# A squared scale moved from score mask and key copies to the value copies

## The edit

The squares are computed between the two key multiplications instead of behind the query multiplications. The value copies become four copies with `key_scale`, in place of two without, and wait for the squares. The key copies become two without scale, in place of four with it. The score mask becomes one multiplication of 128x512, in place of four of 128x128 that also applied the scale.

```diff
 def copy_v(i, j):
                 for m, buf in enumerate((pair[2], pair[3])):
                     act.wait_ge(v_mm, 2 * own(i, j, -1) + m + 1)
-                    act.activation(v_sb[:, j, 2 * m:2 * m + 2, :], buf[:, :, 0:DX], ACT.Copy).then_inc(v_done, 1)
+                    if m == 0:
+                        act.wait_ge(scale_done, own(i, j))
+                    for c in (2 * m, 2 * m + 1):
+                        ins = act.activation(v_sb[:, j, c, :], buf[:, c % 2, 0:DX], ACT.Copy, scale=key_scale[:, j, c:c + 1])
+                    ins.then_inc(v_done, 1)
 def copy_kt(i, j):
                 wait(act, dz_mm, states_through(i, j, -1))
-                act.wait_ge(scale_done, own(i, j))
-                for c in range(TILES):
-                    if c % 2 == 0:
-                        act.wait_ge(kt_mm, 2 * own(i, j, -1) + c // 2 + 1)
-                    ins = act.activation(kt_sb[:, c, :], pair[2][:, c // 2, (c % 2) * D:(c % 2) * D + D], ACT.Copy,
-                                         scale=key_scale[:, j, c:c + 1])
-                    if c % 2:
-                        ins.then_inc(kt_done, 1)
+                copy_banks(lambda m: kt_sb[:, 2 * m:2 * m + 2, :].rearrange("p c n -> p (c n)"), pair[2], kt_mm,
+                           2 * own(i, j, -1), kt_done)
 def rotate(i, j, m):      # VectorE
                 for dst, table in ((by_cos, tables), (by_sin, tables + 1)):
                     ins = dve.tensor_tensor(dst[:, m, :, :], src[:, :, :],
                                             rope_sb[:, table, j:j + 1, :].to_broadcast([P, 2, W]), ALU.mult)
+                    if m == 0 and table == tables:
+                        take_key_scale(i, j)
                 ins.then_inc(rope_mult, 1)
 def masked(i, j):
                 wait(dve, o_mm, 2 * own(i, j, -1))
-                dve.wait_ge(scale_done, own(i, j))
-                for c in range(TILES):
-                    ins = dve.scalar_tensor_tensor(p_sb[:, c, :], pair[1][:, 0, c * P:(c + 1) * P],
-                                                   key_scale[:, j, c:c + 1], mask_sb[:, :], ALU.mult, ALU.mult)
-                ins.then_inc(p_done, 1)
+                dve.tensor_tensor(p_sb[:, :, :], pair[1][:, 0, :].rearrange("p (c n) -> p c n", n=P),
+                                  mask_sb[:, :].unsqueeze(1).to_broadcast([P, TILES, P]), ALU.mult).then_inc(p_done, 1)
 def turn(i, j):           # VectorE
                 if lives(i, j, 0):
                     rotate(i, j, 1)
-                    take_key_scale(i, j)
```

## The program it belongs to

```python
h = concatenate([cls_tok, tok(x)], axis=1)        # (16, 1025, 256)
a = (h - mean) / sqrt(var + eps)                  # layer norm
Q, K, V = rope(a @ W_Q), rope(a @ W_K), a @ W_V
ret = einsum("bqd,bkd->bqk", Q, K) * D            # D = 0.96875 ** (n - m) for n >= m, else 0
h = h + ret @ V
a = (h - mean) / sqrt(var + eps)
h = h + moe(a)                                    # 8 experts, top 2
```

## Baseline

| | |
|---|---|
| median of 3 runs | 1456.74 us (1455.47 to 1458.01) |
| the profiled execution's own time | 1458.14 us |
| its span in the profile | 1456.4 us |
| TensorE (PE) busy | 1299.8 us, 89% |
| VectorE (DVE) busy | 1025.2 us, 70% |
| GpSimd (POOL) busy | 985.0 us, 68% |
| ScalarE (ACT) busy | 734.1 us, 50% |
| granted clock of TensorE, mean | 0.968 |

### Profiler output for the unedited kernel

One profiled execution on the slowest core, in us unless ns is written; L12 is line 12 of the kernel. 1 busy time (PEld: TensorE's weight loads), 2 busy tenths in 40 slices (PEclk: granted clock), 3 DMA queues, 4 the chain that ended last, 5 costly groups with the idle time before them and its releaser, 6 DMA issues. The chain is left out here.

```text
span 1456.4 us, 28956 instructions
## 1 busy us (share of the span) xinstructions
PE 1299.8 (89%) x8082; PEld 1130.3 (78%) x8083; DVE 1025.2 (70%) x2964; ACT 734.1 (50%) x1400; POOL 985.0 (68%) x822
## 2 busy tenths in 40 slices
PE   5899999999999999999999943999899989989992
PEld 5688888888888888888888832888788778877881
DVE  3688888888888888888888874565555555555551
ACT  1234333242424334242423324888888888877771
POOL 1236666666656666666666673688888888888887
PEclk9899999999999999999999975999999999999996
DMA  4711223121222222121222245688888888888875
GB/s 167 271 44 68 97 75 104 70 98 71 89 88 79 100 75 104 67 100 71 90 88 79 72 155 210 127 150 147 147 149 147 147 148 148 146 145 144 141 116 64
DMA packets 99537, 167.34 MB, mean 115 GB/s; under 512 B 15488, under 2 KB 75696, under 8 KB 99120
## 3 DMA queue, kind: packets, MB, share of 16 engines
q0 software_dynamic: 53952, 73.47, 27.4%
q1 hardware_dynamic: 45552, 93.47, 20.9%
HBM read 67.13 MB, written 99.77 MB: 115 GB/s over the span
## 5 line engine op out<-in xcount | busy, mean ns | idle before, releaser
L1590 POOL DMA_INDIRECT out<-raw,row_of x288 | 444.1, 1542 | 110.4 <-issue 66.7
L1222 POOL DMA_INDIRECT records<-rec,place_of x256 | 254.9, 996 | 75.0 <-issue 73.3
L1413 PE MATMUL pair<-every,g_hi 128*128 x1152 | 226.4, 288 | 40.3 <-DVE y_full L1541 39.5
L1413 PEld LDWEIGHTS pair<-every,g_hi 128*128 128x128 f32 x1152 | 183.9, 191 | 67.9 <-issue 67.8
L718 ACT ACTIVATE kt_sb<-pair,key_scale 128x256 f32<-128x256 f32 x128 | 50.2, 475 | 350.5 <-PE pair L498 350.5
L1394 PE MATMUL pair<-x_hi,w_sb 128*128 128x512 f32 x576 | 199.5, 407 | 0.0
L1532 DVE TENSOR_TENSOR g_lo<-pair,g_hi 128x512 fp32r<-128x512 f32 x144 | 92.7, 686 | 130.4 <-ACT g_hi L1465 130.4
L1413 PE MATMUL pair<-every,g_lo 128*128 x576 | 163.6, 284 | 0.0
L1474 ACT ACTIVATE raw<-y_full,share 128x256 f32<-128x256 f32 x288 | 123.0, 497 | 47.1 <-DVE y_full L1541 46.5
L531 PE MATMUL pair<-z_sb,q_sb 128*128 128x264 f32 x512 | 134.8, 386 | 0.0
L1541 DVE TENSOR_TENSOR y_full<-pair,b_sb 128x512 f32<-128x512 f32 x144 | 92.8, 686 | 59.1 <-issue 54.0
(11 more groups left out here) (196 smaller groups left out, 3128.8 us busy)
## 6 DMA issues: line engine op xcount, KB each, us to landing
x_in<-records SPq DMA_DIRECT2D x72, 544.0 KB, 4.7
x_sb<-x_fm SPq DMA_DIRECT2D x32, 512.0 KB, 3.5
out<-r_sb SPq DMA_DIRECT2D x32, 512.0 KB, 3.0
records<-pad SPq DMA_DIRECT2D x15, 544.0 KB, 4.7
out<-raw,row_of POOLq DMA_INDIRECT x288
records<-rec,place_of POOLq DMA_INDIRECT x258, 2.4
raw<-w SPq DMA_DIRECT2D x16, 256.0 KB, 5.3
rope_sb<-rope SPq DMA_DIRECT2D x1, 2048.0 KB, 7.6
```

The source lines that it names most:

```text
L1222: pool.indirect_dma_start(records, bass.IndirectOffsetOnAxis(ap=place_of[:, j, n, c:c + 1], axis=0), rec[:, j, c, :], None).then_inc(scatt ...
L1413: mm = pe.matmul(dst, x[:, o, k, c * P:(c + 1) * P], w, start=(n == 0), stop=(n == 3 * KC - 1))
L1590: pool.indirect_dma_start(out, bass.IndirectOffsetOnAxis(ap=row_of[:, j, c:c + 1], axis=0), y_sb[:, j, c, :], None, compute_op=ALU.add).th ...
```

## Forecast, written ahead of the run

The prediction took a loop of VectorE and GpSimd to bound first-phase turns, with the second phase unchanged. 16 x 0.07 + 16 x 0.28 = 5.6 us, added to 1456.7, gave about 1462 us, range 1456.5 to 1465.5.

## Measured

About level: a run takes 0.36% more time than it did.

The changed kernel took 1461.61 us (median of 7 runs, 1460.15 to 1462.88) against 1456.21 us for the kernel before, measured beside it (7 runs, 1455.47 to 1458.01). The ratio is 1.0036 with a 95% interval of 1.0026 to 1.0045: 5.4 us slower. The profiled execution has a span of 1461.1 us, and TensorE's mean granted clock is 0.969, as it was (0.968).

What follows compares the result with a forecast made beforehand.

Steps and rivals of the forecast that it cites:

- VectorE and GpSimd bind a turn, and not TensorE: First phase: a loop of VectorE and GpSimd sets a turn's length; VectorE waits 2.25 us, GpSimd 4.18 us.
- the savings would bring nothing: Shorter score mask, ScalarE key copies and squares removed behind the query multiplication lie off the loop; no time gained.
- the rival that the prediction named: First phase: first_rstd earlier or delay lost in slack, turns some 0.1 us shorter, about 1453.5 us; faster by over 0.2%: 0.08.
- The instruction's cost, 0.07 us a turn: Squares ahead of VectorE's second key multiplication occupy it for 0.07 us, the whole cost in an even turn.
- The wait in odd turns, about 0.2 us: VectorE's squares wait for first_rstd, ready at 427.77 after the slot at 427.61; about 0.28 us with the squares.
- Sixteen turns with this wait and sixteen without: First phase's 32 turns: 16 even at 0.07 us and 16 odd at 0.28 us, 5.6 us in all.
- the later value copies do no harm: Value copies start later, but retention needs them about two microseconds afterwards and TensorE's idle time absorbs a small delay.
- The sum: First phase's added cost on VectorE over 32 turns, 16 x 0.07 + 16 x 0.28 = 5.6 us.

## Review

### Why the prediction was right

The main cause of the measured outcome: the squares of the inverse deviation were put between VectorE's two key multiplications, which lie on the loop that sets the length of a turn. There they cost 0.07 us in an even turn of the steady stretch and 0.26 us in an odd one, 5.3 us over 32 such turns; the kernel got 5.4 us slower (ratio 1.0036, 1.0026 to 1.0045). With only the squares moved, and values, keys and mask left as before, the kernel was slower by a ratio of 1.0048 (1.0031 to 1.0065); with the squares done by GpSimd and all the rest of the change kept, it was as fast as before (0.9997, 0.9988 to 1.0007).

- **That VectorE and GpSimd bind a turn, and not TensorE: right.** VectorE waits for GpSimd's second inverse deviation; GpSimd starts its part when VectorE's query multiplication ends; VectorE is nearly full from the end of its wait to that multiplication. With the squares on GpSimd and the value copies held back until TensorE idled 1.16 us at an odd turn's retention, sixteen turns took 404.05 us against 403.83 us before. TensorE's busy share of 89% of the span does not show this.
- **That the savings would bring nothing: right.** The mask fell from 1.12 to 0.69 us, and VectorE's wait behind it grew from 2.25 to 2.79 us. With the squares alone moved up, the place that they left behind the query multiplication brought nothing either (1463.95 us). In the kernel that keeps all savings and has no squares on VectorE, the time is that of before to within its interval (1.7 us less to 1.0 us more), so the rival that the prediction named, a turn shorter by some 0.1 us from earlier keys and mask (1453.5 us), does not show.
- **The instruction's cost, 0.07 us a turn: right.** It was read as the distance between two starts, not as the 0.15 us for which the row shows it busy. With the instruction kept and its wait removed, sixteen turns grew by 1.14 us, 0.07 us each, and the two key multiplications started 1.20 us apart instead of 1.14 us.
- **The wait in odd turns, about 0.2 us: right.** `first_rstd` ended at 428.70 us where VectorE could have started the squares at 428.55; the start came at 428.74, 0.19 us late. Between the kernel without this wait and the changed kernel, sixteen turns differ by 406.66 - 404.97 = 1.69 us, or 0.21 us in each odd turn.
- **Sixteen turns with this wait and sixteen without: too favourable.** In the changed kernel 13 turns are without it and 19 have it, three even ones among them. Counted turn by turn the two key multiplications start 6.4 us further apart in all than at 1.14 us each, 0.75 us of it in the last turn. That the sum of 5.6 us came so close to 5.4 us is therefore in part luck; the start of the first phase differs by one to two microseconds between the traces (its third row `keep` starts at 142.05 us before and at 140.89 us after), which hides a difference of this size.
- **That the later value copies do no harm, since the retention comes about two microseconds after them: right in the outcome, with a term left out.** In the odd turn the retention came 1.81 us after the start of the copies, but the four copies themselves take 1.60 us, which the prediction did not count, and the retention waited for them with 0.37 us of TensorE's time idle. The conclusion held for the other reason given, that TensorE has idle time to absorb a small delay.

The sum was 5.6 us and the forecast 1462 us; 5.4 us and 1461.6 us were measured.

### What to carry to other kernels

When work is moved to an earlier place in an engine's order, price two things: its slot between the neighbours' starts, and whether its input is ready there. In this kernel a value that was needed 8 us later was always ready; for the place moved up it was 0.15 us too late in every second turn of the steady stretch. Before counting a saving, find the wait that ends behind it; if that wait only grows by what was saved, as VectorE's did here from 2.25 to 2.79 us, the place to work is what it waits for. An engine that idles at the right moment can take such a small operation for nothing, even if it is part of the loop itself: GpSimd did the squares, 0.20 us, while it waited for VectorE, and the whole loss went away (ratio 0.9997, 0.9988 to 1.0007).

### What the runs showed of the hardware that was not expected

GpSimd's small operations on 128x4 elements stretch while VectorE splits the pixels (`pixels_lo`, two inputs in SBUF). In the changed kernel's even turn that split ran from 400.76 to 401.99, and GpSimd's power, started at 400.96, took 1.93 us; started at 427.66, just after the odd turn's split had ended at 427.48, it took 1.04 us. In the odd turn the addition ahead of it, started at 426.54 within the split, took 1.04 us, and 0.23 us in the even turn, where it ran ahead of the split. The key multiplications, which read one operand from PSUM, show no such effect: the odd turn's power (427.66 to 428.70) ran beside one (427.41 to 428.63) almost to its end and took 1.04 us.

The stretch does not by itself tell odd turns from even ones, since each has one stretched operation: from the start of the addition to the end of the power it is 2.24 us in the even turn (400.65 to 402.89) and 2.16 us in the odd one (426.54 to 428.70). What differs is VectorE. In the even turn it idles 0.32 us between the moments and the split, which gives GpSimd the time; in the odd turn it goes straight on. This idle time, 0.31 to 0.38 us, stands in twelve turns of the changed kernel, those in which the loop over images (two turns a pass) begins a pass anew. In exactly these twelve turns, and in the very first one, the squares cost only 0.07 us; the even turns outside the repeated passes cost as much as the odd ones. The profile books the idle time to "issue", so what takes it is not shown.

The Trainium skill, "SBUF — State Buffer", section "Who interferes with whom", says that VectorE and GpSimd share one pair of SBUF ports under an exclusive lock. The rows above agree with that in time: 0.8 to 0.9 us are added to the GpSimd operation that starts within the split, and it ends 0.90 us (the power) and 0.10 us (the addition) behind the split's end, within its unstretched length. No run here took the split away, so the cause of the stretch is not shown.
